# Waits for landings between GpSimd's indirect gathers in a decoder layer with routed experts

## What was changed

GpSimd gets further semaphore waits, each for the landing of gathers that it issued before. Before row gathers 4 and 8 (counted from 0) it waits for the row gather just before. Before the first token gather it waits for the last eight row gathers, and before the fifth for the first four token gathers. Before result gathers 4, 8, 12, 16, 20, 24 and 28 it waits for the one just before. Nothing else is changed.

```diff
+ROW_PAUSES = (4, 8)
+BURST = 4
...
             for n in range(ROWS):
                 wait(pool, t_x, n - STEPS + 1)
+                if n in ROW_PAUSES:
+                    pool.wait_ge(d_g[(n - 1) % STEPS], 16 * ((n - 1) // STEPS + 1))
                 pool.indirect_dma_start(out=xg[:, n % STEPS, :], out_offset=None, in_=h_dram,
...
             for t in range(NT):
                 pool.wait_ge(t_gu, SH + 7 + t // 2)
+                if t == 0:
+                    for n in range(ROWS - STEPS, ROWS):
+                        pool.wait_ge(d_g[n % STEPS], 16 * (n // STEPS + 1))
+                if t == HT:
+                    pool.wait_ge(d_xt[0], 16 * HT)
                 pool.indirect_dma_start(out=x_all[:, t, :], out_offset=None, in_=x2_dram,
...
                     needed = [pool.value_load(need[1][0:1, k * NT + i:k * NT + i + 1], min_val=1, max_val=UNITS) for i in range(NT)]
+                if n and n % BURST == 0:
+                    last_t, last_k = gather_order[n - 1]
+                    pool.wait_ge(d_yg[last_t][place_of(last_k)], 32 if last_k == 1 else 16)
                 pool.wait_ge(t_gu, SH + min(NB, FIRST_BESIDE + n // 3))
                 pool.wait_ge(y_done, needed[k * 2 + t // HT if k < 2 else t])
```

## What the kernel has to compute

```python
x = x + attn(layernorm(x))              # 4 x 256 tokens, 16 heads of 128
x = x + xattn(layernorm(x), token_ids)  # one of 4 experts, by the token's id
...
logits = xs @ router_w.T                # xs: layernorm(x), 1024 x 256
scores = sigmoid(logits)
_, idx = top_k(scores + bias, 4)
w = take_along_axis(scores, idx, axis=1)
w = w / (w.sum(-1, keepdims=True) + 1e-20)
for e in range(32):                     # a scan over the experts
    out += (silu(xs @ w_gate[e]) * (xs @ w_up[e])) @ w_down[e] * combine[:, e]
out = out + mlp(xs, sw_gate, sw_up, sw_down)
x = x + out
```

## Baseline

| | before |
|---|---|
| time, median of 3 | 495.58 us |
| profiled execution, its own time | 495.65 us |
| its span | 493.9 us |
| PE busy | 464.6 us (94%) |
| DVE busy | 386.2 us (78%) |
| ACT busy | 290.8 us (59%) |
| POOL busy | 204.6 us (41%) |
| L870 row gathers on POOL | 32, 33.6 us busy |
| L898 result gathers on POOL | 32, 31.8 us busy |

### One profiled run, no edit

The page is one execution under the profiler, slowest core; times in us unless marked ns, Lnnn a source line. Parts: engine busy times, 40 slices in busy tenths (PEclk is TensorE's granted clock), DMA queues, the critical chain, the costliest instruction groups (busy, mean ns, idle before and its releaser), DMA issues.

```text
span 493.9 us, 11508 instructions
## 1 busy us (share of the span) xinstructions
PE 464.6 (94%) x3407; PEld 399.8 (81%) x3407; DVE 386.2 (78%) x997; ACT 290.8 (59%) x750; POOL 204.6 (41%) x248
## 2 busy tenths in 40 slices
PE   6999999999999999999999999897998787999993
PEld 6789899899999999899899899886987454665552
DVE  5679987987987987987987988768879587656762
ACT  1667666665765765765756757464553355565550
POOL 4328722422521521521520503632620777457773
PEclk9999999999999999999999999999999999999998
DMA  6451310210210210220210095219997245655665
GB/s 186 142 119 41 99 43 6 86 49 0 86 52 0 85 53 0 70 69 0 65 42 0 1 361 193 86 66 298 305 291 236 86 140 154 202 176 156 196 179 177
DMA packets 60662, 56.72 MB, mean 115 GB/s; under 512 B 4896, under 2 KB 57968, under 8 KB 60528
## 3 DMA queue, kind: packets, MB, share of 16 engines
q1 hardware_dynamic: 55984, 45.18, 30.9%
q0 software_dynamic: 3936, 10.55, 7.6%
q10 hardware_dynamic: 704, 0.52, 0.3%
HBM read 45.72 MB, written 16.81 MB: 127 GB/s over the span
## 4 chain that ended last, share of the span: by engine, by line
PE 75%; DVE 9%; POOL 4%; DMA 4%; issue 4%; ACT 1%; DVEq 1%; SPq 0%; POOLq 0%; ACTq 0%
PE bank L997 19%; PE bank L998 18%; PE bank L999 18%; PE bank L1078 6%; PE bank L1399 6%; PE bank L1422 2%; DMA y_dram<-ysb 2%; PE bank L1003 2%; POOL yg L898 1%; POOL h_row L748 1%; PE bank L1411 1%; PE bank L1386 1%; POOL xs_dram L817 1%; DVE qk_lo L1802 1%; DMA yg<-y_dram,y_slot 1%
## 5 line engine op out<-in xcount | busy, mean ns | idle before, releaser
L708 POOL TENSOR_TENSOR w_lo<-st_c,w_hi 128x512 fp32r<-128x512 f32 x32 | 41.2, 1287 | 175.2 <-ACT w_hi L1488 175.2
L1525 ACT ACTIVATE prob<-bank,nmax 128x256 f32<-128x256 f32 x128 | 59.6, 471 | 74.1 <-DVE nmax L1810 73.6
L1810 DVE TENSOR_REDUCE nmax<-bank 128x2 f32<-128x512 f32 x64 | 44.0, 688 | 23.9 <-PE bank L999 23.9
L1825 DVE TENSOR_SCALAR prob<-prob,rinv 128x256 f32<-128x256 f32 x128 | 57.5, 491 | 2.3
L1802 DVE SCALAR_TENSOR_TENSOR qk_lo<-bank,b_col,qk_hi 128x512 fp32r<-128x512 f32 x64 | 47.6, 744 | 14.6 <-ACT qk_hi L1517 14.5
L1517 ACT ACTIVATE qk_hi<-bank,b_col 128x512 fp32r<-128x512 f32 x64 | 44.0, 688 | 22.1 <-PE bank L999 20.9
L997 PE MATMUL bank<-hT_hi,w_lo 128*128 128x512 f32 x128 | 51.3, 401 | 1.4 <-DVE qk_lo L1802 1.2
L1399 PE MATMUL bank<-moe_w,xT 128*64 x192 | 46.6, 385 | 5.5 <-DVE gate_of_odd L2121 3.7
L998 PE MATMUL bank<-hT_lo,w_hi 128*128 128x512 f32 x128 | 50.7, 396 | 0.0
L999 PE MATMUL bank<-hT_hi,w_hi 128*128 128x512 f32 x128 | 50.4, 394 | 0.0
L870 POOL DMA_INDIRECT x_in<-h_dram,source x32 | 33.6, 1050 | 32.1 <-DVE column_of L2080 19.5
(11 more groups left out here) (288 smaller groups left out, 1498.6 us busy)
## 6 DMA issues: line engine op xcount, KB each, us to landing
y_dram<-ysb SPq DMA_DIRECT2D x24, 256.0 KB, 2.8
moe_w<-in_w_gate SPq DMA_DIRECT2D x8, 512.0 KB, 8.2
moe_w<-in_w_up SPq DMA_DIRECT2D x8, 512.0 KB, 7.9
moe_w<-in_w_down SPq DMA_DIRECT2D x4, 1024.0 KB, 9.0
st_c<-in_wq_codes SPq DMA_DIRECT2D x16, 128.0 KB
st_c<-in_wk_codes SPq DMA_DIRECT2D x16, 128.0 KB
st_c<-in_wv_codes SPq DMA_DIRECT2D x8, 256.0 KB
st_c<-in_wo_codes SPq DMA_DIRECT2D x8, 256.0 KB
```

The lines of the kernel that those rows point to most:

```text
L1525: ex = act.activation(prob[:, i % 4, qt, :], bS[i % 2][:, qt * S:(qt + 1) * S], ACT.Exp, bias=nmax[:, i % 2, qt:qt + 1], scale=-1.0, accum ...
L1810: dve.tensor_reduce(nmax[:, i % 2, :], bS[i % 2][:, :].rearrange("p (q k) -> p q k", q=2), AX.X, ALU.min).then_inc(v_max, 1)
L1825: sc = dve.tensor_scalar(prob[:, j % 4, qt, :], prob[:, j % 4, qt, :], rinv[:, j % 2, qt:qt + 1], None, ALU.mult)
```

## A guess before measuring

The prediction took GpSimd's stream of result gathers to set the kernel's end, not TensorE. It summed 495.58 + 12.15 us for seven waits + 0.3 us for TensorE to about 508.0 us, range 505.0 to 511.0.

## On the chip

Slower: a run takes 4.8% more time than it did.

With the waits the kernel took 519.17 us (median of 8 runs, 517.65 to 520.81); before it took 495.73 us (median of 8 runs, 494.54 to 496.77). The ratio is 1.0475, with a 95% interval of 1.0451 to 1.0499, or 23.5 us more. The forecast was 508.0 us, with a range up to 511.0.

The account below looks back on a forecast made before the run.

Parts of the forecast that it names:

- That GpSimd's stream of result gathers sets the end, so that waits in it count in full: Kernel end: result gathers issue one per 1.25 us, so anything put between them moves the end by its full length.
- The price of a wait, 1.85 us from a landing of 3.1 us less the 1.25 us to the next gather: Result gathers: each of six waits costs about 1.85 us; the first, before the fifth gather, about 1.05 us.
- the sum: Seven waits among the result gathers: 1.05 + 6 x 1.85 = 12.15 us.
- The two waits among the row gathers, at some 3 us, hidden in the 3.17 us for which GpSimd waited for TensorE, with 0.3 us left for TensorE: Row gathers: some 3 us fits GpSimd's idle before the 29th; 0.3 us allowed for TensorE awaiting its third pair of rows.
- The waits around the token gathers hidden in the 3.16 us before the first result gather: Token gathers: the wait amid them costs about 1.85 us, inside 3.16 us of waiting for a store.
- the one ahead of the token gathers as free: Before the first token gather: this wait comes when the rows have landed, so it should be hidden.
- That drained bursts might let stores and landings come sooner: Rival, gathers, stores and reads: less mutual slowing; 495 us, or 494 us with a small gain; faster 0.02, same 0.02.

## Review

### Why the prediction was right in its direction and too low in its size

**The main cause.** The wait behind every fourth result gather. GpSimd issues the 32 result gathers one per 1.25 us, and the last one sets the end of the kernel; each of the seven waits lets its stream run dry. With these seven waits alone the kernel took 514.0 us, 3.45% (17.1 us) more than before, out of 4.75% for the whole change.

**That GpSimd's stream of result gathers sets the end, so that waits in it count in full: right.** The last result gather starts at 509.71 us in place of 485.88, 23.8 us later, and the span from the first to the last instruction grew by 23.9 us.

**The price of a wait, 1.85 us from a landing of 3.1 us less the 1.25 us to the next gather: too small.** This is the term that was mis-sized. The seven steps from gather to gather took 3.5 to 4.9 us, and the waits cost 18.3 us in the trace, in place of 12.15. Most of the missing 6.1 us is a restart that the sum put at nothing. The next gather starts 0.76 us after the landing that it waits for, for instance at 497.26 against 496.50 us, since the sequencer's steps ahead of a gather no longer run while the gather before is being issued; over the seven waits that makes 5.6 us. The landings waited for were also somewhat longer than seven times the median of 3.1 us, 22.7 against 21.7 us, the last one with 4.17 us, and the steps before had been 0.5 us longer than reckoned. Moving the wait shows the restart: with each wait put on the gather two back, which had started 2.5 us earlier, the steps were still 2.4 to 2.9 us and the kernel 1.97% slower; on the gather four back it was 0.23% slower. So it is not the wait instruction that costs, but that the stream runs dry.

**The two waits among the row gathers, at some 3 us, hidden in the 3.17 us for which GpSimd waited for TensorE, with 0.3 us left for TensorE: wrong.** With these two waits alone the kernel took 0.80% (4.0 us) more. They cost 4.4 us, as the restart counts here too, and one later row gather took 1.25 us longer to issue, for a reason that stays open. And the idle time of GpSimd was the lead of the row gathers over TensorE. With it gone the 30th row gather still started 3.1 us late, TensorE waited for its landing, and from the ninth product on the results were evicted 3.3 us later, with their stores and the first result gather behind them. That it lands so late is not of the waits' making: it took 5.6 us to land before, 6.1 us with the row waits alone and 7.4 us with the result waits alone.

**The waits around the token gathers hidden in the 3.16 us before the first result gather: wrong.** With them alone the kernel took 0.63% (3.1 us) more. The fifth token gather started 7.9 us later in the whole change, where 1.85 us had been reckoned: 4.0 us came with the first token gather, and the step over the wait took 444.14 - 439.01 = 5.13 us, where 1.25 us stood before, with a landing of 4.4 us. The forecast took the one ahead of the token gathers as free, yet the last rows landed at 434.43 us, after the store that had released these gathers (432.2 us), and the restart came on top. And VectorE waits for all eight token gathers in the midst of the products; it stood idle for 4.22 us, which the forecast did not look at.

**Both together.** Row and token waits together cost 0.74%, no more than either alone (0.80% and 0.63%), and the first result gather starts 67.0 us after the first row gather both with the row waits alone and with the two sorts together (before 62.0 us): the delays overlap and do not add up. With the 3.45% of the result waits that makes 4.2%, and the whole change 4.75% (4.51 to 4.99). The remainder of about 0.5% is near the sum of the intervals, and no run took it apart further. It is not that one sort of wait makes the other dearer: from the first to the last result gather it was 59.7 us with all waits and 59.6 us with the result waits alone.

**That drained bursts might let stores and landings come sooner: not seen to any use.** The median landing of the result gathers went from 3.1 to 2.9 us, that of the stores of product results from 2.8 to 2.3 us.

The Trainium skill, "DMA: Bandwidth & Descriptors", "Rules for kernel authors", advises, for overlapping a DMA with compute, to issue it early and to wait on its semaphore late, so that its fixed setup cost overlaps. The runs agree: the same seven waits cost 3.45% on the gather just issued and 0.23% on the one issued four earlier. The page's section "Anatomy of one DMA — SWDGE (gpsimd) path" gives a cost of about 2.0 us plus bytes over 436 GB/s, an estimate of 2.3 us for one result gather of 128 KB; the measured landing was 2.9 us after its start, and the measured number decides.

### What to carry to other kernels

The price of waiting for one's own DMA before the next is the step from one issue to the next over the wait, landing plus restart, and it should be taken from a place in the trace where that queue has already run dry, not from the landing alone. A wait placed a few transfers back still bounds the transfers in flight, and costs almost nothing. What it can cost is the lead of the sequencer, which reads values for later gathers while earlier ones are issued; the kernel with its seven waits four gathers back took 1.1 us more than before. Idle time of a producer ahead of its consumer is its lead: before it is spent, look who else waits for that data (here TensorE and VectorE) and how late the slowest landing is, not the median one.

### What the runs showed that was not expected

- TensorE's granted clock fell when it ran out of work. Between 492 and 504 us of the kernel after it was busy for 2.47 of 12 us and the granted clock was 0.50, the lower level of 1.2 GHz:

```profile
492.00:504.00 12.00, 2.47 (x5) 1.57 (x6) 0.97 (x2) 0.00 (x0) 5.85 (x7) 0.50 0.37 105
```

  (Busy time in the stretch: stretch, length, PE, PEld, DVE, ACT, POOL, granted clock, DMA share, GB/s.) The closing products on the gathered results took 634 ns in the median and 379 ns before. It is a consequence and not a cause: from the start of the last gather to the end it is 8.1 us, before 8.0.
- In the profiles of all three kernels with row waits the 27th row gather took 2.25 us to issue; in those of the other five it took 1.0 us. What GpSimd does there is open.
- Single landings are far from the median: 4.17 and 4.33 us for the 28th result gather with the waits, and for the 30th row gather 6.07 us with the two row waits alone and 7.40 us with no row wait at all, against medians of 2.9 to 3.1 us. The start of the first result gather differs by 2 us between kernels that are the same up to it, late where this landing took 7.4 us.
